# A four-layer graph network on one core: one register load a slot in the second attention pass, SyncE transfers issued in other stages, and the last layer's edge products moved into the first attention pass

### What is the reference?

```python
h = relu(layernorm(x)); x = x + relational(h)   # two rounds, 8 edge types:  sum over edges of (h W_type)[src]
h = relu(layernorm(x)); x = x + attention(h)    # 4 heads; keys and values get a projection of edge_attr_64
h = relu(layernorm(x)); x = x + sage(h)         # two rounds: mean over neighbours @ W_l + b + h @ W_r
h = relu(layernorm(x))                          # last layer:
agg = segment_sum(edge_attr_256, dst)
t = leaky_relu(agg @ W1.T + b1)
x = x + (h + (t @ W2.T + b2))
```

### What does the change do?

- Pass two: `weigh` reads the probabilities from `msg`, where ScalarE's `copy_p` puts them, and no longer loads a register; `add` takes a register that was loaded after the `add` of the slot before.
- The start: the tiles' records (`rt`) are loaded first thing from the input, not through a copy in memory; `inspect` does not wait for `x`; the four stores of the walls go from `make_slots` to the first layer norm.
- The counts: chunk 1 is loaded in the attention's output projection, not ahead of it; the last loads of round one of `average` go to round two. The output projection's weights are loaded a stage earlier. The loads of the window's address have no bounds stated any more.
- The third layer norm gets the inverse counts and, on GpSimd behind ScalarE, the bias add that ran beside the first steps of `average`.
- The last layer's two products of the edge sums, with the leak, run in pass one of attention, four node blocks' turns, products and uses between the slots; `average` keeps one product a block. To make room, `SPILL` goes from 4 to 3 and the ring of turned one-hots from 4 to 3.

```diff
@@ inspect
+                    sp.dma_start(rt[:, :, :, :].rearrange("q c p f -> q c (p f)"),
+                                 a["records"][0:EP, :].rearrange("(c q p) f -> q c (p f)", c=CH, q=TQ)).then_inc(rt_loaded, 16)
                     sp.wait_ge(x_cleared, 1)
...
                     load_weights(sp, w_rel, a["l0_w1"])
-                    sp.wait_ge(x_loaded, 48)
@@ sort_edges
-                    with sp.If(flag < 1):
-                        sp.dma_start(records.rearrange("(p t) c -> p (t c)", p=P),
-                                     a["records"][0:EP, :].rearrange("(p t) c -> p (t c)", p=P)).then_inc(copied, 16)
-                        sp.wait_ge(copied, 16)
@@ make_slots
-                    sp.wait_ge(walls_ready, 1)
-                    for k in range(4):
-                        sp.dma_start(breaks_store[k, 0:TILES, :].rearrange("(c q) e -> q c e", c=CH), walls[:, k * CH:(k + 1) * CH, :]).then_inc(breaks_stored, 16)
-                        sp.dma_start(breaks_store[k, TILES:, :], ident[0:TGROUPS * GT - TILES, :]).then_inc(breaks_stored, 16)
...
+                    sp.sem_inc(loaded, 1)
+                    sp.wait_ge(x_loaded, 48)
@@ layernorm
+                if follow is not None:
+                    @block.gpsimd
+                    def _(pool):
+                        FOUR = 4
+                        for b in range(0, NB, FOUR):
+                            pool.wait_ge(normed, norm_tiles[0] - NB + b + FOUR)
+                            pool.tensor_tensor(x[:, b:b + FOUR, :], x[:, b:b + FOUR, :],
+                                               bias[follow].unsqueeze(1).to_broadcast([P, FOUR, D]), ALU.add).then_inc(pool_added, 1)
@@ attention, pass one
-        SPILL = 4
+        SPILL = 3
...
-            onehot_t = sb("onehot_t", [P, 4, 2 * P], F32, ctx)
+            onehot_t = sb("onehot_t", [P, 3, 2 * P], F32, ctx)
...
+                    def turn_sums(j):
+                        pe.wait_ge(sum_used, j)
+                        for k in range(2):
+                            ins = pe.transpose(ps[:, 3, k * P:(k + 1) * P], esum[:, j // 2, k * P:(k + 1) * P], ident[:, :])
+                        ins.then_inc(sum_turned, 1)
+
+                    def multiply_sums(j):
+                        if j == 0:
+                            pe.wait_ge(weights_loaded, sum_weights)
+                        pe.wait_ge(sum_copied, j + 1)
+                        for k in range(2):
+                            ins = pe.matmul(ps[:, 3, D:2 * D], sum_t[:, k * P:(k + 1) * P], w_sum[j % 2][:, k, :], start=k == 0, stop=k == 1)
+                        ins.then_inc(sum_product, 1)
...
+                        if k // BESIDE < NB and k % BESIDE in (0, 4):
+                            turn_sums(2 * (k // BESIDE) + k % BESIDE // 4)
+                        if k // BESIDE < NB and k % BESIDE in (2, 6):
+                            multiply_sums(2 * (k // BESIDE) + k % BESIDE // 4)
...
+                    def copy_sums(j):
+                        v.wait_ge(sum_turned, j + 1)
+                        v.tensor_copy(sum_t[:, :], ps[:, 3, 0:D]).then_inc(sum_copied, 1)
+
+                    def use_sums(j):
+                        v.wait_ge(sum_product, j + 1)
+                        rows_of = esum[:, j // 2, :]
+                        if j % 2 == 0:
+                            chain.link(v.tensor_tensor(rows_of, ps[:, 3, D:2 * D], bias["l3_b1"], ALU.add))
+                            v.scalar_tensor_tensor(rows_of, rows_of, SLOPE, rows_of, ALU.mult, ALU.max).then_inc(sum_used, 1)
+                        else:
+                            v.tensor_tensor(rows_of, ps[:, 3, D:2 * D], bias["l3_b2"], ALU.add).then_inc(sum_used, 1)
@@ attention, pass two
                     def weigh(k):
-                        needed = slot_needs(v, k)
-                        v.wait_ge(p_ready, min(k // (GT // 2) + 1, TGROUPS))
+                        v.wait_ge(p_copied, k + 1)
...
-                        if k >= 4:
-                            v.wait_ge(b_product, k - 3)
-                        p = weights[:, bass.ds(needed - 1, 1), :, :].rearrange("p o j h -> p (o j) h").unsqueeze(3).to_broadcast([P, 2, HEADS, HC])
+                        p = msg[:, k % 4, :, DM:WM].unsqueeze(3).to_broadcast([P, 2, HEADS, HC])
...
-                    def add(k):
-                        at = slot_block_of(v, k)
+                    def add(k, at):
...
+                    at = bass.ds(v.value_load(pair_blocks[0:1, 0:1]), 1)
                     for k in range(PSLOTS + 2):
                         if k < PSLOTS:
                             weigh(k)
                         if k >= 2:
-                            add(k - 2)
...
+                            add(k - 2, at)
+                            if k - 1 < PSLOTS:
+                                at = bass.ds(v.value_load(pair_blocks[0:1, k - 1:k]), 1)
@@ load_count_chunk
-            at = bass.ds(sp.value_load(window_slot[0:1, k:k + 1], min_val=0, max_val=ASLOTS - 1), 1)
+            at = bass.ds(sp.value_load(window_slot[0:1, k:k + 1]), 1)
@@ average
-                    load_weights(sp, w_self[0], products[0][1])
-                    load_weights(sp, w_self[1], products[1][1])
+                    load_weights(sp, w_self, w_product)
                     load_weights(sp, w, w_mean)
-                    for n in range(chunk0 + 2, min(chunk0 + CHUNKS + 2, 2 * CHUNKS)):
+                    for n in range(2, CHUNKS + 1) if layer == 0 else range(CHUNKS + 1, 2 * CHUNKS):
                         load_count_chunk(sp, n)
...
-                        if i % 2 == 0 and i // 2 < 2 * NB:
+                        if i % 2 == 0 and i // 2 < NB:
                             turn_in(i // 2)
-                        if i % 2 == 1 and i // 2 < 2 * NB:
+                        if i % 2 == 1 and i // 2 < NB:
                             multiply(i // 2)
@@ the program
-    layernorm("norm0", write=False)
+        store_walls = make_slots()
+    layernorm("norm0", write=False, outputs=store_walls)
...
+                load_weights(sp, w_out, a["w_m2n_t"])
                 load_count_chunk(sp, 0)
-                load_count_chunk(sp, 1)
...
-    project("att_out", [(plain(h), DM)], a["w_m2n_t"], D, [(D, "dve", add_to(x, None), False)], measure=True)
-
-
-    layernorm("norm2", measured=True)
...
+    project("att_out", [(plain(h), DM)], None, D, [(D, "dve", add_to(x, None), False)], weights=w_out, measure=True,
+            issue=lambda sp: load_count_chunk(sp, 1))
...
+    layernorm("norm2", measured=True, meanwhile=inverse_counts, follow="l2_b2")
...
-    def leak(c, v):
-        c.link(v.scalar_tensor_tensor(esum[:, :, :], esum[:, :, :], SLOPE, esum[:, :, :], ALU.mult, ALU.max))
-    on_all(leak)
-    average(1, s, a["l2_w2"][0:D, :], mean_to_x,
-            [(s, a["l2_w2"][D:2 * D, :], self_to_x), (esum, a["l3_w2_t"], edges_second)], measure=True)
+    average(0, h, a["l2_w1"][0:D, :], relu_mean_to_s, a["l2_w1"][D:2 * D, :], self_to_s)
+    average(1, s, a["l2_w2"][0:D, :], mean_to_x, a["l2_w2"][D:2 * D, :], self_to_x, measure=True)
```

More of the change, by code:

```diff
@@ L214, in build @@
     breaks_stored = sem("breaks_stored")
+    x_loaded, rt_loaded = sem("in_x_loaded"), sem("in_rt_loaded")
     chain = Chain(nc.vector, sem("vector_chain"))
@@ L248, in inspect @@
             count = sb("count", [P, 1], F32, ctx)
-            loaded, filled, iotas, x_cleared, x_loaded = (
-                sem(f"in_{n}") for n in ("loaded", "filled", "iotas", "x_cleared", "x_loaded"))
+            loaded, filled, iotas, x_cleared = (sem(f"in_{n}") for n in ("loaded", "filled", "iotas", "x_cleared"))
             counted, total = sem("breaks_counted"), sem("breaks_total")
@@ L315, in sort_edges @@
             rec = sb("rec", [P, RB, 4], I32, ctx)
-            copied, tri_ready, totals_ready, prefix_ready, prefix_taken, places_ready, rec_staged, tick = (
-                sem(f"sort_{n}") for n in ("copied", "tri", "totals", "prefix", "taken", "places", "staged", "tick"))
+            tri_ready, totals_ready, prefix_ready, prefix_taken, places_ready, rec_staged, tick = (
+                sem(f"sort_{n}") for n in ("tri", "totals", "prefix", "taken", "places", "staged", "tick"))
             bucket_chunks = [(b0, min(b0 + 512, BUCKETS)) for b0 in range(0, BUCKETS, 512)]
@@ L466, in make_slots @@
             whole = scratch(spare_more, P, 2, TILES)
-            loaded, table_ready, product_ready, walls_ready = (sem(f"slots_{n}") for n in ("loaded", "table", "product", "walls"))
+            loaded, table_ready, product_ready = (sem(f"slots_{n}") for n in ("loaded", "table", "product"))
             PAIR_BEGUN, FIELDS, PAIR_PICK, A_BEGUN, A_PICK, UPTO = range(1, 7)
@@ L473, in _ @@
                 def _(sp):
-                    sp.dma_start(rt[:, :, :, :].rearrange("q c p f -> q c (p f)"),
-                                 records.rearrange("(c q p) f -> q c (p f)", c=CH, q=TQ)).then_inc(loaded, 16)
-                    sp.wait_ge(walls_ready, 1)
```

(101 more changed lines are left out.)

33 lines of the change are left out of this document (11 added, 22 removed).

### What does the profiler show before the change?

How to read it: one execution, slowest core, us unless ns; L and a number is a source line. 1 busy time by engine, 2 the same in 40 slices (tenths; PEclk the granted TensorE clock), 3 DMA queues, 4 the chain that set the end, 5 groups by cost and what they waited for, 6 DMA issues and landing times. The chain is left out here.

```text
span 2761.8 us, 46161 instructions
## 1 busy us (share of the span) xinstructions
PE 2094.7 (76%) x7871; PEld 1340.8 (49%) x7871; DVE 1644.1 (60%) x3864; ACT 866.3 (31%) x2411; POOL 1100.4 (40%) x1198
## 2 busy tenths in 40 slices
PE   2797777776997999986677777567664269977996
PEld 1343334433445777775555555455553135534553
DVE  4324998988227777776466666644446355545555
ACT  0122443443221111111488787533331111000001
POOL 0002777776106777771477777433331010000000
PEclk9899999999998999998899999755555689998998
DMA  3234555554337887882576666422221202221211
GB/s 119 87 134 167 172 172 167 171 172 145 130 144 240 238 245 238 237 240 79 161 196 194 193 187 193 134 76 75 76 77 46 51 15 60 52 65 35 60 45 37
DMA packets 301332, 367.62 MB, mean 133 GB/s; under 512 B 75147, under 2 KB 246995, under 8 KB 295296
## 3 DMA queue, kind: packets, MB, share of 16 engines
q1 hardware_dynamic: 181152, 166.13, 19.6%
q0 software_dynamic: 47952, 131.00, 16.7%
q10 hardware_dynamic: 71968, 67.71, 7.5%
HBM read 252.06 MB, written 113.34 MB: 132 GB/s over the span
## 5 line engine op out<-in xcount | busy, mean ns | idle before, releaser
L684 POOL DMA_INDIRECT ring<-table,tile_index x666 | 639.3, 960 | 593.2 <-POOLq L1490 390.9
L733 PE MATMUL ps<-ring,onehot 128*128 x1488 | 420.9, 406 | 101.8 <-SPq L712 55.1
L775 ACT ACTIVATE code_hot<-iota_s,count_code 128x321 bf16<-128x321 f32 x492 | 248.3, 556 | 588.3 <-DVE counts L799 332.1
L684 POOL DMA_INDIRECT ring<-kv_table,tile_index x333 | 315.0, 946 | 178.4 <-issue 86.8
L733 PEld LDWEIGHTS ps<-ring,onehot 128*128 128x128 f32 x1488 | 266.7, 196 | 200.9 <-issue 168.0
L1558 PE MATMUL ps<-w_rel,rel_tt 128*128 128x512 f32 (+1 forms) x720 | 302.0, 575 | 0.3 <-DVE rel_tt L1576 0.2
L1362 PE MATMUL ps<-kve,onehot 128*128 128x132 f32 x744 | 224.8, 458 | 98.1 <-issue 85.0
L799 DVE SCALAR_TENSOR_TENSOR counts<-counts,count_keep,ps 128x321 uint16<-128x321 uint16 x492 | 268.3, 545 | 16.6 <-issue 0.6
L758 DVE TENSOR_TENSOR sums<-ps,sums 128x257 f32 (+1 forms) x372 | 206.6, 556 | 111.2 <-PE ps L738 90.7
L1362 PEld LDWEIGHTS ps<-kve,onehot 128*128 128x128 f32 x744 | 174.0, 323 | 148.9 <-issue 93.8
L1717 DVE TENSOR_TENSOR sums<-count_in 128x512 f32<-128x512 uint16 x200 | 222.1, 1124 | 30.5 <-PE ps L1663 29.3
(11 more groups left out here) (252 smaller groups left out, 2784.7 us busy)
## 6 DMA issues: line engine op xcount, KB each, us to landing
features<-in_edge_attrs SPq DMA_DIRECT2D x166, 256.0 KB
table<-ring SPq DMA_DIRECT2D x40, 1024.0 KB, 3.8
count_store<-counts ACTq DMA_DIRECT2D x123, 321.0 KB
count_in<-count_store SPq DMA_DIRECT2D x320, 80.2 KB, 1.9
ring<-ve_store SPq DMA_DIRECT2D x93, 256.0 KB
ve_store<-kve ACTq DMA_DIRECT2D x46, 512.0 KB
ring<-table,tile_index POOLq DMA_INDIRECT x666
radial<-in_edge_attrs SPq DMA_DIRECT2D x166, 64.0 KB
```

Source lines behind the costliest of these rows:

```text
L684: pool.indirect_dma_start(ring[:, t % (2 * PRING), 0:table.shape[1]], None, table, bass.IndirectOffsetOnAxis(ap=tile_index[:, column, t:t ...
L733: ins = pe.matmul(ps[:, s % BANKS, 0:width], onehot[:, 2 * s % RING + j, :], ring[:, at, 0:width].rearrange("p o c -> p (o c)"), start=j = ...
L775: act.activation(code_hot[:, k % 8, :], iota_s[:, 0:ASTEP], ACT.Sigmoid, bias=count_code[:, k:k + 1], scale=SHARP).then_inc(a_hot_ready, 1)
```

### How fast was the old version?

| what | value |
|---|---|
| median time of 3 runs | 2764.47 us (2764.09 to 2766.19) |
| time of the profiled execution | 2763.54 us |
| its span | 2761.8 us |
| TensorE (PE) busy | 2094.7 us, 76% |
| VectorE (DVE) busy | 1644.1 us, 60% |
| GpSimd (POOL) busy | 1100.4 us, 40% |
| ScalarE (ACT) busy | 866.3 us, 31% |
| GpSimd's gathers of pass one | 333 of 946 ns, one every 1.25 us (1540.48, 1541.73, 1542.98 us) |
| VectorE's first and last score work of pass one | 1356.9 to 1767.3 us |
| VectorE's work on the slots of pass two | 1787.5 to 2112.4 us |
| TensorE's mean granted clock, 1850 to 2150 us | 0.50 of full speed |
| TensorE busy, 2250 to 2500 us | 218.8 of 250 us |

### What was predicted before the run?

Pass two was taken as bound by VectorE's own sequence, the mean layer by TensorE. Savings of 76 + 25 + 26 + 9 + 30 + 45 less 5 make 206 us, so 2764 becomes about 2558 us, between 2520 and 2598.

### What happened to the run time?

| | before | after |
|---|---|---|
| median | 2765.33 us (4 runs, 2764.09 to 2772.33) | 2503.39 us (4 runs, 2501.87 to 2506.49) |
| span of the profiled execution | 2761.8 us | 2500.1 us |

A forecast was written before the change was run, and what follows sets the result against it.

The forecast's parts named there:

- second attention pass: Pass two: one of VectorE's two register loads goes, a slot falls from 1.71 to about 1.3 us, saving 76 us.
- The step that failed: Pass two, VectorE: 0.57 and 0.42 us of a 1.71 us slot are idle, where each operation waits for its register.
- The floor that was not one: Pass two: TensorE's 1.22 us a slot at half clock stands close behind VectorE's expected 1.3 us.
- The counts: End of attention: loads holding it for 70.13 us, split over two stages, hide behind other work, saving 26 us.
- The bias add: Ahead of the mean layer: 10.96 us blocking VectorE's first widening, moved behind the norm, costs perhaps 2, saving 9 us.
- The start: Kernel start: VectorE gets its records near 13 us instead of 35.62, and the walls' stores leave the path, saving 25 us.
- The mean layer: Bound by TensorE; half of the 82.0 us of node products leaves it, with their turns, saving 45 us.
- the leak and the wait for SyncE: Between the mean layer's rounds: 5.49 us and the 24.93 us that waited for SyncE's loads go, saving 30 us.
- In pass one: Attention's first pass: products fit behind GpSimd's gathers, which set the pace; shorter spills and added work cost about 5 us.
- the strongest way to slower: Attention's first pass falls out of step on tighter rings, losing over 1.2 us in each of 186 slots; slower 0.02.

### Why was the prediction right in its direction, and wrong on the second attention pass?

The forecast was 2558 us, between 2520 and 2598; the kernel took 2503.4 us.

**The main cause.** Of the 262 us, 134 come from the second attention pass, and they come from one thing: the weighing no longer loads a register. With the weighing changed alone (no load; the probabilities from a fixed place, where ScalarE puts them) and the add's load left just ahead of the add, the kernel took 2491.4 us; with only the add's load moved earlier and the weighing's load kept it took 2645.6 us; with the old pass two in the otherwise changed kernel 2636.8 us (one run). What goes with the load, its checks and the computed address of the operand, was not tried apart from it. The move of the add's load is no part of the gain: with its bounds stated the kernel took 2491.6 us with the move and 2491.4 without. Leaving these bounds out, as the change did, cost 12 us.

**The step that failed: the idle times were taken for waits behind the work.** The forecast read the old slot of 1.71 us as 0.42 and 0.30 us of work plus 0.57 and 0.42 us of waiting for two registers, took one wait away and kept the rest, at 1.3 us. The queue's own instructions show another sum. The load for the add started at 1900.2 us, together with the weighing at 1900.16 us; it took 0.30 us, the check of its value 0.19 and 0.02 us, the address at its use 0.07, with gaps and a wait for a semaphore between, and the add began at 1901.00. The step from weighing to add was therefore 0.84 us and the next one 0.87 us, though the operations differ (0.42 and 0.30 us): each step was the queue's time, and the work ran in its shadow. With the weighing's load out, the step from add to weighing falls from 0.87 to 0.22 us, less than the add's own 0.30 us, and the step that keeps its load still takes 0.72 us: 0.94 us together, where the forecast had 1.3. The idle time in brackets was only the part of the queue's time that stuck out from behind the work, so it could not be subtracted as if it were all of it.

The Trainium skill, "Perfetto Trace Analysis", section "DVE / Act Engine Instruction", says that the sequencer hands an instruction to a wait queue and is then ready for the next one, while the engine executes later. The trace agrees: the load at 1900.2 us runs beside a weighing that lasts until 1900.58.

**The floor that was not one.** The forecast put TensorE's 1.22 us a slot at half clock close behind VectorE. With one more product a slot to keep TensorE busy, the granted clock of the old pass two went from 0.50 to 1.00 (from 1.2 to 2.4 GHz), a slot's product from 1.22 to 0.69 us, and pass two took 325.7 us instead of 324.7 (one run each). So the low clock did not set the old slot, and a higher one alone gained nothing there. It rose to 0.99 in the changed kernel, where the slots are shorter and TensorE idles 0.30 us ahead of a slot's product instead of 0.49; a slot of 1.0 us has no room for a product of 1.22 us, so it needs the higher clock, and a floor taken at the low clock is not one for a faster loop.

The Trainium skill, "TensorE: Matmul & The Clock Gate", Part 1, says that the low clock is the default and activity releases it; the clock that rose from 0.50 to 1.00 with one added product a slot agrees.

**The counts: right, and larger.** The two chunks held SyncE for 70.13 us behind pass two, and the forecast split them over two stages at an unchanged price. But the load of each transfer's address had also lost its stated bounds, which took a transfer from 1.10 to 0.86 us. With the bounds put back the kernel took 2518.9 us: 15.5 of the 46 us of this stretch are the checks, and without them the split gave 31 where 35 were forecast (the bias add with it). By the forecast's own figures the two stages took 70 and 24 us and would take about 35 each, which gains 24 us and not the 26 that it put down. The bias add ended at 2043.93 us, 3.8 us behind ScalarE's last norm operation (2040.17), where about 2 were forecast.

**The start: smaller.** 16 us instead of 25. The records were there in time; but the block ends when SyncE has issued all its transfers, and the issue of the last part of `x` held the queue from 5.56 to 20.05 us, 14.49 us instead of 3.87 before. One more transfer, that of the records, now stands ahead of it; that this is the reason was not tried. VectorE began on the records at 24.17 us, not 13.

**Right as said.** The mean layer is bound by TensorE and gave 42.8 us for the products that left it (45 forecast); the leak and the wait for SyncE gave 30.7 (30). In pass one the products fitted behind GpSimd's gathers, which kept their pace (420.5 us from the first to the last, 417.6 before), so the loss that the forecast named as the strongest way to slower, 1.2 us in each slot, did not come; the stretch to the first weighing grew by 8.8 us (5 forecast), 4.8 of them behind the last gather.

**Left open.** How the 8.8 us of pass one divide between shorter spills, the smaller ring and the products, and why the issue of `x` took longer; neither was tried.

### What carries over to other kernels?

In a loop of short operations, count the register loads on an engine's queue before its work: a load with its checks set a step of 0.6 to 0.87 us here, whatever operation of 0.3 or 0.4 us ran beside it, so taking one of two loads away nearly halved the loop. Read the queue's own instructions by line (they are not in the busy time or the timeline's VectorE rows), and when two steps with different work have the same length, suspect the queue. Let another engine that has time do the lookup and leave the data at a fixed place.

### What did the runs show that was not expected?

- Leaving out the bounds of a register load does not always save their check: for an operand of VectorE the checks came back at the use (two of 23 ns and a doubled address computation, 57 and 190 ns) and the kernel was 12 us slower than with the bounds stated (2503.4 against 2491.6 us), 0.06 us a slot; for SyncE's transfers they fell away, 0.23 us each.
- A load moved earlier in VectorE's queue was not hidden: with both loads behind the add, add to weighing took 1.22 us in the median instead of 0.87, and the slot 1.81 us instead of 1.74. The 0.07 us fit the one check more, of 23 ns with the gap around it, that the add has without bounds; the load's place was worth nothing.
- A half clock on TensorE cost nothing in the old pass two: 324.7 us with it and 325.7 without (one run each).
